# Reordering the head pipeline of a fused attention and LoRA kernel, and swapping two copies between engines

**Trace summary.** One profiled execution on the slowest core, in us unless ns is written; L12 is line 12 of the kernel. 1 busy time (PEld: TensorE's weight loads), 2 busy tenths in 40 slices (PEclk: granted clock), 3 DMA queues, 4 the chain that ended last, 5 costly groups with the idle time before them and its releaser, 6 DMA issues.

```text
span 868.5 us, 14514 instructions
## 1 busy us (share of the span) xinstructions
PE 761.6 (88%) x5152; PEld 668.7 (77%) x5152; DVE 598.3 (69%) x1610; ACT 374.4 (43%) x940; POOL 338.6 (39%) x313
## 2 busy tenths in 40 slices
PE   2499987998999997899999997899999999997773
PEld 1499865776879995777899995777889998785672
DVE  5999965777386775677477775577468583564956
ACT  3454455666423244566423244466423334544012
POOL 2576742566454431245434430344535431221000
PEclk9989999999999998999999998999999999999855
...
DMA packets 104056, 153.29 MB, mean 176 GB/s; under 512 B 7344, under 2 KB 75952, under 8 KB 103984
## 3 DMA queue, kind: packets, MB, share of 16 engines
...
...
## 4 chain that ended last, share of the span: by engine, by line
PE 45%; DVE 24%; ACT 7%; DMA 6%; issue 4%; POOL 3%; ACTq 0%; DVEq 0%; POOLq 0%
PE bank L767 11%; PE bank L768 10%; PE bank L769 10%; PE bank L904 3%; PE bank L863 3%; DVE prob_t L1249 3%; ACT prob L1028 2%; PE bank L844 2%; DVE prob L1233 2%; DMA out<-work 2%; DVE filt L1152 2%; PE bank L894 2%; DMA w_pair<-kept_pairs 2%; DVE o_lo L1254 1%; ACT xt L962 1%
## 5 line engine op out<-in xcount | busy, mean ns | idle before, releaser
L767 PE MATMUL bank<-f_hi,w_pair 128*128 128x256 f32 x768 | 220.6, 287 | 15.2 <-DVE f_lo L1156 4.6
L768 PE MATMUL bank<-f_lo,w_pair 128*128 128x256 f32 x768 | 216.3, 282 | 0.0
L769 PE MATMUL bank<-f_hi,w_pair 128*128 128x256 f32 x768 | 216.2, 281 | 0.0
L1406 POOL TENSOR_TENSOR w_pair<-raw,w_pair 128x512 fp32r<-128x512 f32 (+1 forms) x107 | 144.8, 1363 | 128.7 <-ACT w_pair L978 128.5
L767 PEld LDWEIGHTS bank<-f_hi,w_pair 128*128 128x128 f32 x768 | 146.2, 190 | 20.2 <-DVE f_lo L1156 5.7
L1417 POOL TENSOR_TENSOR prob<-prob,rtotal 128x512 f32<-128x512 f32 x64 | 84.4, 1331 | 198.4 <-DVE rtotal L1241 198.4
L768 PEld LDWEIGHTS bank<-f_lo,w_pair 128*128 128x128 f32 x768 | 146.2, 190 | 0.5
L769 PEld LDWEIGHTS bank<-f_hi,w_pair 128*128 128x128 f32 x768 | 146.1, 190 | 0.0
L1028 ACT ACTIVATE prob<-prob,ntop 128x128 f32<-128x128 f32 x256 | 99.3, 391 | 46.4 <-DVE ntop L1237 45.9
L978 ACT ACTIVATE w_pair<-raw 128x512 fp32r<-128x512 f32 (+1 forms) x120 | 71.2, 611 | 65.7 <-PE bank L769 40.8
L1413 POOL TENSOR_TENSOR k_t<-q_t 128x256 f32<-128x256 f32 x48 | 41.7, 889 | 67.6 <-ACT q_t L995 63.7
...
## 6 DMA issues: line engine op xcount, KB each, us to landing
...
```

The source lines that it names most:

```text
L767: pe.matmul(dst, w_h, m_h, start=start, stop=False)
L768: pe.matmul(dst, w_h, m_l, start=False, stop=False)
L769: return pe.matmul(dst, w_l, m_h, start=False, stop=stop)
L1406: pool.tensor_tensor(lo, raw_of(k)[:, 0:n], hi.bitcast(F32), ALU.subtract).then_inc(*split_low_pool.now(k))
```

**Starting point.**

- Times of three runs: 865.19, 869.96, 875.45 us; median 869.96
- Profiled execution: 870.3 us, its span 868.5 us
- Busy, share of the span: PE 88%, PEld 77%, DVE 69%, ACT 43%, POOL 39%
- Mean granted TensorE clock: 0.952
- Chain that ended last: PE 45%, DVE 24%, ACT 7%, DMA 6%, issue 4%, POOL 3%

**Reference program.**

```python
def attn(inputs):                              # inputs: layernorm(x)
    x = conv1d(inputs, conv_w, width 3, 'SAME') + conv_b    # 1024 -> 3 x 256
    q, k, v = split(x, 3)                      # blocks of 128 tokens
    qh = einsum('btd,dhe->bthe', q, wq) + bq   # 16 heads of 64; kh, vh alike
    scores = einsum('bqhe,bkhe->bhqk', qh * scale, kh)
    p = softmax(where(causal, scores, -1e9))
    o = einsum('bhqk,bkhe->bqhe', p, vh)
    o = einsum('bqhe,hed->bqd', o, wo) + bo
    return o @ proj_w + proj_b
x = x + layernorm(attn(layernorm(x)))
x = x + layernorm(lora_experts(layernorm(x)))  # 4 experts of rank 16, top 2 by a router
```

**Modification.** The stages of a head step stand in another order, in `make`. Before: output part, [transpose of the next input], turned probabilities, scores, value products, query, key. Now: [transpose], turned probabilities, scores, output part, query, value products, key. The copy of the turned probabilities goes from VectorE to ScalarE, the copy of the query from ScalarE to VectorE. The matmuls of the two heads of a pair alternate in the scores and in the value products. In `make` also: the statistics of the next input follow key and values of step 0 (they stood ahead of the steps), scaling is spread over steps 0 and 1, the eight transposes lie in steps 2 to 9 instead of 1 to 8, all eight exps of a pair stand ahead of `o_hi`, and the second half of `normalise` stands behind the query. In `SIDE` most LoRA work lies two slots earlier, and `LOAD_X` one slot earlier.

```diff
@@ -47,12 +47,12 @@
 
 SIDE = [
     (9, "project_out", ("side", "turn") * 2), (10, "norm2", 0, TB), (12, "add_norm2", 0, 1), (13, "add_norm2", 1, 1),
-    (14, "add_norm2", 2, 1), (15, "add_norm2", 3, 1), (16, "x1_stats", 0, 1), (16, "lora_turn", 0), (17, "x1_stats", 1, 1),
-    (18, "x1_stats", 2, 1), (18, "lora_mid", 0), (18, "lora_turn", 1), (19, "x1_stats", 3, 1), (20, "norm3", 0, TB),
-    (20, "lora_mid", 1), (20, "lora_turn", 2), (22, "mid_out", 0), (22, "mid_out", 1), (22, "lora_mid", 2), (22, "lora_turn", 3),
-    (24, "lora_mid", 3), (25, "mid_out", 2), (25, "mid_out", 3), (26, "gates", 0, TB), (29, "turn_mid", 0, TB),
-    (30, "lora_out", 0, 2), (34, "out_scale", 0, 2), (37, "lora_out", 2, 2), (36, "out_shift", 0, 2), (37, "store", 0, 2),
-    (40, "out_scale", 2, 2), (41, "out_shift", 2, 2), (42, "store", 2, 2),
+    (14, "add_norm2", 2, 1), (14, "lora_turn", 0), (15, "add_norm2", 3, 1), (16, "x1_stats", 0, 1), (16, "lora_mid", 0),
+    (16, "lora_turn", 1), (17, "x1_stats", 1, 1), (18, "x1_stats", 2, 1), (18, "lora_mid", 1), (18, "lora_turn", 2),
+    (19, "x1_stats", 3, 1), (20, "norm3", 0, TB), (20, "lora_mid", 2), (20, "lora_turn", 3), (21, "mid_out", 0), (21, "mid_out", 1),
+    (22, "lora_mid", 3), (23, "mid_out", 2), (23, "mid_out", 3), (24, "gates", 0, TB), (27, "turn_mid", 0, TB),
+    (28, "lora_out", 0, 2), (32, "out_scale", 0, 2), (34, "out_shift", 0, 2), (35, "lora_out", 2, 2), (35, "store", 0, 2),
+    (38, "out_scale", 2, 2), (39, "out_shift", 2, 2), (40, "store", 2, 2),
 ]
 
 TAIL = [
@@ -65,9 +65,8 @@
 ]
 
 FILL = {HP: 2, HP + 1: 3, HP + 2: 3}
-TURN_FIRST = {2: 1, 3: 2, 4: 3, 5: 4, 6: 5, 7: 6, 8: 7}
-TURN_LAST = {1: 0}
-LOAD_X = {43: (0, 1), 46: (2, 3)}
+TURN_X = {2: 0, 3: 1, 4: 2, 5: 3, 6: 4, 7: 5, 8: 6, 9: 7}
+LOAD_X = {42: (0, 1), 45: (2, 3)}
 
 
 def slot_order(b, turn):
@@ -402,43 +401,38 @@
                 if t >= 2 and more:
                     put("x_stats", b + 1, 2 * t - 4)
                     put("x_stats", b + 1, 2 * t - 3)
-            if more:
-                self.std("ln1", b + 1, 0, TB)
             self.settle()
             for i in range(HP + LAG):
-                head, first, last = 1 <= i <= HP, None, None
-                if more:
-                    first, last, late = TURN_FIRST.get(i), TURN_LAST.get(i), TURN_LAST.get(i - 1)
+                head, values = 1 <= i <= HP, 2 <= i < HP + 2
+                kt = TURN_X.get(i) if more else None
+                early = kt is not None and i > 2
+                if early:
+                    self.turn_x(b + 1, kt)
+                    put("copy_x", b + 1, kt)
+                    put("filter_x", b + 1, kt)
+                if values:
+                    self.turn_prob(b, i - 2)
+                if early:
+                    put("x_hi", b + 1, kt)
+                if head:
+                    self.scores(b, i - 1)
+                if kt is not None and not early:
+                    self.turn_x(b + 1, kt)
+                    put("copy_x", b + 1, kt)
+                    put("filter_x", b + 1, kt)
+                if i == 1 and more:
+                    for t in range(TB // 2, TB):
+                        put("scale_x", b + 1, t)
+                if head:
+                    for part in range(2):
+                        put("exp", b, i - 1, 0, part)
+                    put("normalise", b, i - 1, 0)
+                    for part in range(2):
+                        put("exp", b, i - 1, 1, part)
+                if kt is not None and not early:
+                    put("x_hi", b + 1, kt)
                 if i >= LAG:
                     self.project_wo(b, i - LAG)
-                if more and late is not None:
-                    put("x_hi", b + 1, late)
-                    put("x_lo", b + 1, late)
-                if first is not None:
-                    self.turn_x(b + 1, first)
-                    put("copy_x", b + 1, first)
-                    put("filter_x", b + 1, first)
-                    put("x_hi", b + 1, first)
-                if 2 <= i < HP + 2:
-                    self.turn_prob(b, i - 2)
-                if head:
-                    self.scores(b, i - 1)
-                    put("exp", b, i - 1, 0, 0)
-                if 2 <= i < HP + 2:
-                    self.attend(b, i - 2)
-                if last is not None:
-                    self.turn_x(b + 1, last)
-                if head:
-                    put("exp", b, i - 1, 0, 1)
-                    put("normalise", b, i - 1, 0)
-                if first is not None:
-                    put("x_lo", b + 1, first)
-                if head:
-                    put("exp", b, i - 1, 1, 0)
-                    put("exp", b, i - 1, 1, 1)
-                    put("normalise", b, i - 1, 1)
-                if last is not None:
-                    put("copy_x", b + 1, last)
                 if i == 0:
                     self.project_v(b, 1, 0)
                 elif i == 1:
@@ -446,14 +440,21 @@
                     self.project_v(b, 1, 3)
                 if i < HP:
                     self.project_qk(b, i, 0)
+                if head:
+                    put("normalise", b, i - 1, 1)
+                if kt is not None:
+                    put("x_lo", b + 1, kt)
+                if values:
+                    self.attend(b, i - 2)
+                if i < HP:
                     self.project_qk(b, i, 1)
                 if i == 0:
                     self.project_v(b, 1, 1)
-                if i == 0 and more:
-                    for t in range(TB):
+                    if more:
+                        self.std("ln1", b + 1, 0, TB)
+                elif i == 1 and more:
+                    for t in range(TB // 2):
                         put("scale_x", b + 1, t)
-                if last is not None:
-                    put("filter_x", b + 1, last)
                 if more and i in FILL:
                     self.conv_chunks(b + 1, done, done + FILL[i])
                     done += FILL[i]
...
@@ -836,13 +837,15 @@
                 w.wait_ge(*q_out(b, h))
                 w.wait_ge(*k_out(b, h))
                 for g in range(2):
-                    rows = slice(g * DH, (g + 1) * DH)
                     if h:
                         w.wait_ge(*masked(b, h - 1, g))
-                    for t in range(TB):
-                        toks = slice(t * P, (t + 1) * P)
+                for t in range(TB):
+                    toks = slice(t * P, (t + 1) * P)
+                    for g in range(2):
+                        rows = slice(g * DH, (g + 1) * DH)
                         ins = pe.matmul(score_banks[g][:, toks], q_t[rows, toks], k_t[rows, toks], start=True, stop=True)
-                    ins.then_inc(*scored.now(b, h, g))
+                        if t == TB - 1:
+                            ins.then_inc(*scored.now(b, h, g))
 
             def turn_prob(b, h):
                 for g in range(2):
@@ -855,13 +858,15 @@
             def attend(b, h):
                 acc = take(("attend", b, h))
                 for g in range(2):
-                    head = (2 * h + g) * DH
                     w.wait_ge(*prob_t_full(b, h, g))
-                    for t in range(TB):
+                for t in range(TB):
+                    toks = slice(t * P, (t + 1) * P)
+                    for g in range(2):
+                        head = (2 * h + g) * DH
                         w.wait_ge(*v_out(b, head // 512, t))
-                        toks = slice(t * P, (t + 1) * P)
                         ins = pe.matmul(acc[g * DH:(g + 1) * DH, toks], v[:, t, head:head + DH], prob_t[:, g, toks], start=True, stop=True)
-                    ins.then_inc(*attended.now(b, h, g))
+                        if t == TB - 1:
+                            ins.then_inc(*attended.now(b, h, g))
 
             def project_wo(b, h):
                 if h == 0:
@@ -1014,13 +1019,13 @@
                     w.wait_ge(*x1_done(b - 1, t))
                 act.activation(v[:, t, n * 512:(n + 1) * 512], banks_of[kind][i][:, :], ACT.Copy).then_inc(*v_out.now(b, n, t))
 
-            def project_qk(b, h, j):
-                if j == 0:
-                    kind, i, _ = plan.bank["project_qk", b, h, j]
-                    w.wait_ge(*qk_done(b, h, 0))
+            def turn_prob(b, h):
+                for g in range(2):
+                    kind, i, _ = plan.bank["turn_prob", b, h, g]
+                    w.wait_ge(*prob_turned(b, h, g))
                     if h:
-                        w.wait_ge(*scored(b, h - 1, 1))
-                    act.activation(q_t[:, :], banks_of[kind][i][:, :], ACT.Identity, bias=head_bias(0, h)).then_inc(*q_out.now(b, h))
+                        w.wait_ge(*attended(b, h - 1, g))
+                    act.activation(prob_t[:, g, :], banks_of[kind][i][:, :], ACT.Copy).then_inc(*prob_t_full.now(b, h, g))
 
             def exp(b, h, g, part):
                 w.wait_ge(*ntop_done(b, h, g))
...
@@ -1217,12 +1222,12 @@
```

(20 more changed lines are left out.)

8 lines of the change are left out of this document (4 added, 4 removed).

**Outcome.** Run time went down by 2.9%.

The changed kernel takes 844.64 us (median; 842.04 to 846.71) against 869.77 for the kernel before: ratio 0.9706, 95% interval 0.9643 to 0.977. That is faster, by 25 us, and inside the range of 815 to 852; the likeliest value of 831 was missed by 14 us. The profiled execution has a span of 844.9 instead of 868.5.

A forecast was written before the change was run, and what follows sets the result against it. It took TensorE to bound the kernel. Gains of 31.6 us in batches 1 and 2, 6.3 in batch 0 and 4.6 in batch 3, less 3.4 in the convolution, made 39.1 off 870.3: 831 us, range 815 to 852.

The forecast's parts named there:

- Alternating: Head step, TensorE: alternating two heads' matmuls shortens the scores by 0.55 us and the value products by 0.45.
- Rivals 1 and 2: Head step: value products gain nothing, 852 us (chance 0.08); neither scores nor value products gain, 874, no change (chance 0.05).
- a chain through VectorE: Head step, batches 1 and 2: from scores through exps and VectorE copies, 8.67 us, just under TensorE's 8.93.
- The step's sum: TensorE's head step, batches 1 and 2: 9.91 - 0.55 - 0.45 - 0.33 + 0.2 + 0.15 = 8.93 us.
- The new key wait of 0.15: Head step: the key waits for the query's copy on VectorE, 0.15 us (bounds 0 to 0.5).
- the extra switch: Head step: a fourth switch of matmul shape, where the old order had three, costs TensorE 0.2 us.
- Batch 0: Steps of batch 0: GpSimd's weight splits between two normalisings make 10.5 us, 0.4 more than before (10.2 to 11.1).
- rival 4: Head steps, above all batch 0: the clock falls at TensorE's waits between turned probabilities; 893 us, slower, chance 0.04.
- Start of the stage: Head-stage start, batches 1 and 2: fourth scores 11.0 us earlier, half-clock stretches gone; batch 0 gains 7.3.
- rival 3: Start of the head stage: statistics delay the masks and the clock falls as now; 845 us, chance 0.13.
- The end of the stage: End of the head stage, last products and a shorter wait: 1.0 us won in each of batches 0 to 2.
- The convolution: Convolution stage: 1.13 us wait ahead of the first residual transposes, 3.4 lost in three batches; all else in `SIDE` costs nothing.

The follow-up runs named there:

- `old_order_swap`: The kernel before with alternating matmuls and the copies on their new engines, but the old order of stages: 901.85 us, ratio 1.0388.

**Why the prediction was right, and where it was wrong.**

- *Alternating*, -0.55 and -0.45: right in size (-0.55 and -0.49). Rivals 1 and 2 fell. The Trainium skill, "TensorE: Matmul & The Clock Gate", Packing small matmuls, lets a weight load overlap only where the row group differs; the trace does not agree, since here the value products, whose heads use all rows and differ in columns, start 16 passes within 0.82, against 1.31.
- *What bounds the step*: this premise failed. I took the old step as TensorE's, because it rested little. The run with alternating alone shows that a ring through VectorE and ScalarE set it, in which TensorE has the key, the output part and transposes only; the key's wait of 0.33 for `o_lo` was a link of that ring. I had worked out a chain through VectorE for the new order alone. In the new order TensorE does set the step, so the sum of TensorE's work held, but alternating did not earn it by itself as I thought: order and copies had to break the ring.
- *The step's sum*, 8.93, measured 8.48. The key's wait, shown as 0.33, had cost 0.50: from the query's last product to the key's first 0.73 (379.09 to 379.82), where products follow each other every 0.23. The idle time counts from the end shown for a matmul, and the Trainium skill, "Perfetto Trace Analysis", Tensor Engine Instruction, says that this end is an estimate; the trace agrees, since products of 0.39 follow each other every 0.23. The new key wait of 0.15 did not come, and the extra switch cost 0.09 (372.96 to 373.28 is 0.32), not 0.2. With 0.04 more from the value products: 8.93 - 0.17 - 0.15 - 0.11 - 0.04 = 8.46.
- *Odd steps*: one step in seven of batches 1 and 2 takes 9.71, since GpSimd splits a raw weight there too and TensorE waits 1.53 for the second normalising. I had looked at batch 0 only.
- *Batch 0*, forecast 10.5 a step within 10.2 to 11.1: measured 10.6 to 12.25 from the second step on. The term was mis-sized: three splits instead of two in some steps, and clock falls behind the longer waits (three stretches, 13.7 us at half clock, where I had said that none would be left). The mechanism of rival 4 is real, but it stayed in batch 0; `old_order_swap` shows what it costs where it reaches batches 0 to 2.
- *Start of the stage*: first to fourth scores of batch 1 is 26.83 instead of 36.18, a gain of 9.35 (forecast 8.3); no half clock around the masks, so rival 3 fell; that the time came out at its 845 is chance. The 2.7 ahead of the first scores came in part with the old table, where the stretch from the convolution's last product to the first scores took 14.54 and 16.39 instead of 16.98 and 18.05. In the changed kernel it took 20.51 and 19.93.
- *The end of the stage*, 1.0 won in each of batches 0 to 2: wrong in sign. From the last scores to the last product of the output part takes 19.19, 18.64 and 18.66 instead of 17.33, 16.63 and 16.63, since an output part and four transposes more stand there now, and TensorE waits 2.17, 1.70 and 1.70 for GpSimd's normalising. This is 8.9 of the 17 us missed at the seams, up to 5.5 of it moved work as said above; the table `SIDE` has no part in it, as it stays with the old one (19.86, 18.66 and 18.66).
- *The convolution*, "all else in `SIDE` keeps its distances in slots, the slots hide it, and I cost it at nothing": this step failed: the old table alone gives 10.3 us back at the seams, where I had costed 3.4 for the whole stage. I had named stores and loads, but as victim VectorE's statistics. The distances between LoRA stages were kept; those to stages that stayed, the convolution's copies, the splits and the weights' loads, were not. In the residual transposes the waits were 0.98, 0.60 and 0.60 instead of 1.13 each, and 0.5 at another place went away in each batch.
